# Six layers on one core: second x pair turned inside the first gate pass, routed product as a pipeline of single batches

### What does this kernel compute?

```python
x = x + self_attention(layernorm(x))
x = x + window_attention(layernorm(x), ctx)
x = x + lora_mixture(layernorm(x))
# fourth: sparse MLP
s = silu(h @ w_gate.T)                 # h = layernorm(x), I = 2752 columns
_, idx = top_k(-abs(s), I // 2)        # the smaller half of each row ...
s[idx] = 0                             # ... is set to zero
x = x + (s * (h @ w_up.T)) @ w_down.T
x = x + autocorrelation(layernorm(x), ctx)
# sixth: routed linear, 8 experts of rank 16
w = sparsemax(h @ W_router.T + b_router)
x = x + h @ W_base.T + b_base + einsum('bser,bse,ero->bso', h @ lora_A, w, lora_B)
```

### Which lines change?

In the sparse MLP x of pair 1 is turned after the second of the four steps of the first gate pass, into banks 0 to 3, and ScalarE copies it there. The first products of gate 1 now wait for the banks that gate 0 used last. VectorE and ScalarE do three counts of pair 0's search before the first sums and copies of gate 1. In the routed product the unit of the pipeline is one batch: x of the next batch is turned between the two halves of the base product, h is turned ahead of the second half, and the low-rank output follows it; the sum into x of batch b is done at the start of step b+1; loads are reordered, each with a semaphore of its own.

```diff
+SECOND_TURNED = 2
+COUNTS_FIRST = 3
...
                     if first:
+                        some(COUNTS_FIRST)
                         for q in range(STEPS):
                             gate_step(1, 1, q, lambda at: some(1))
...
                 for q in range(STEPS):
                     gate_p1(0, q)
                     silu(0, 0, q)
-                x_taken(1, 1)
+                    if q == SECOND_TURNED - 1:
+                        x_taken(1, 1, 0)
...
                         for q in range(STEPS):
-                            if not (first or second) and q == 0:
-                                some(1)
+                            if q == 0 and not second:
+                                some(COUNTS_FIRST if first else 1)
                             gate_p1(j + 1, q)
...
                         if m >= 4:
                             bank_free(j, m - 4, gate_first, gate_taken)
+                        elif isinstance(j, int) and j == 1:
+                            bank_free(0, LOADS_W - 4 + m, gate_first, gate_taken)
                         product(half, m // NP, m % NP, gate_load(j, m), gate_full)
+                        if isinstance(j, int) and j == 0 and m == NP * SECOND_TURNED - 1:
+                            turn_x(1, 0, start=True)
...
-                turn_x(0)
+                turn_x(0, start=True)
                 gate(0, 0)
-                turn_x(1, first=True)
...
 # routed product, SyncE
+                norm.load_one(sp, 0, 0)
+                sp.dma_start(ident[:, :], eye).then_inc(ident_loaded, 16)
+                sp.dma_start(wa[:, :, :], w_la.rearrange("(c p) n -> p c n", p=P)).then_inc(wa_loaded, 16)
+                sp.dma_start(br[:, :], b_router.to_broadcast([P, ROUTED])).then_inc(br_loaded, 16)
+                norm.load_one(sp, 0, 1)
                 load_columns(sp, wb, w_base, columns(D), wb_loaded)
+                sp.dma_start(wlb[:, :], w_lb).then_inc(wlb_loaded, 16)
+                sp.dma_start(bb[:, :], b_base.to_broadcast([P, D])).then_inc(bb_loaded, 16)
...
+                residual(0, 0)
+                def step(b, it, p, last):
+                    if not last:
+                        norm.load_one(sp, it + 1, p)
+                    if not is_first(b):
+                        store(it if p else it - 1, 1 - p)
+                    if not (last and p == 1):
+                        residual(it if p == 0 else it + 1, 1 - p)
...
 # routed product, VectorE
+                def step(b, it, p, last):
+                    if p == 1:
+                        add(it, 0, last)
+                    elif not is_first(b):
+                        add(it - 1, 1, False)
+                    route(b, it, p, at("h", it, p, last))
+                    if not last:
+                        norm.stats_one(v, it + 1, p)
+                        norm.apply_one(v, it + 1, p)
...
 # routed product, TensorE
+                pe.wait_ge(ident_loaded, 16)
+                turn_x(0, 0, banks.of(("xT",)))
+                pe.wait_ge(wa_loaded, 16)
+                def step(b, it, p, last):
+                    low_rank(b, p, at("h", it, p, last))
+                    base(p, 0, at("y0", it, p, last))
+                    if not (last and p == 1):
+                        turn_x(it if p == 0 else it + 1, 1 - p, at("xT", it, p, last))
+                    turn_h(b, p, at("hT", it, p, last))
+                    base(p, 1, at("y1", it, p, last))
+                    if is_first(b):
+                        pe.wait_ge(wlb_loaded, 16)
+                    pe.wait_ge(hT_ready, b + 1)
+                    for i in range(2):
+                        raised(p, i, at(f"y{i}", it, p, last))
+                each_batch(pe, step)
```

More of the change, by code:

```diff
@@ L1865, in _, with x_taken @@
             def _(act):
-                def x_taken(j, half):
+                def x_taken(j, half, bank=4):
                     for n, to in enumerate((A11, A12, A21, A22)):
                         act.wait_ge(x_turned, 4 * j + (n + 1))
-                        nc.scalar.activation(xT[:, half, to, :, :], PS[:, 4 + n, :].rearrange("p (c t) -> p c t", c=HC),
+                        nc.scalar.activation(xT[:, half, to, :, :], PS[:, bank + n, :].rearrange("p (c t) -> p c t", c=HC),
                                              ACT.Copy).then_inc(xT_ready, 1)
@@ L1963, in _, with turn_x @@
             def _(pe):
-                def turn_x(j, first=None):
+                def turn_x(j, bank=4, start=False):
                     for n in range(4):
@@ L1969, in turn_x @@
                             pe.wait_ge(norm.ready[p], j + 1)
[L1970 to L1974, removed]
+                        if not start:
+                            pe.wait_ge(sT_ready, len(TURNS) * (j - 2) + (EARLY + n + 1))
                         for c in range(4 * i, 4 * i + 4):
-                            last = nc.tensor.transpose(PS[:, 4 + n, (c % 4) * P:(c % 4 + 1) * P],
+                            last = nc.tensor.transpose(PS[:, bank + n, (c % 4) * P:(c % 4 + 1) * P],
                                                        norm.xn[:, p, c * P:(c + 1) * P], ident[:, :])
@@ L2459, in routed_linear @@
         norm = Norm(nc, sb, sem, slots, x_in)
-        loaded = sem("loaded")
+        ident_loaded = sem("ident_loaded")
+        wa_loaded = sem("wa_loaded")
+        br_loaded = sem("br_loaded")
+        bb_loaded = sem("bb_loaded")
+        wlb_loaded = sem("wlb_loaded")
         wb_loaded = [sem(f"wb_loaded{i}") for i in range(len(columns(D)))]
@@ L2465, in routed_linear, with uses, at @@
         biased = [sem(f"biased{p}") for p in range(2)]
-        xT_s = slots("xT")
-        h_s = slots("h")
-        hT_s = slots("hT")
+        xT_ready = sem("xT_ready")
+        h_ready = sem("h_ready")
+        hT_ready = sem("hT_ready")
         y_ready = [sem(f"y_ready{p}") for p in range(2)]
[L2471 to L2478, removed]
+        def uses(last):
+            found = []
+            for p in range(2):
+                found.append(((p, "h"), (5 * p,)))
+                found.append(((p, "y0"), (1 + 5 * p,)))
+                if not (last and p == 1):
+                    found.append(((p, "xT"), (2, 3)))
+                found.append(((p, "hT"), (5 * p,)))
+                found.append(((p, "y1"), (4 + 3 * p,)))
+            return found
+        banks = Banks(sem, "bank", 8, [(("xT",), (2, 3))], uses(False), uses(True))
+        full, free = banks.full, banks.free
+        def at(name, it, p, last):
+            return banks.of((p, name), it, last)
         with nc.Block() as block:
@@ L2483, in _ @@
             def _(sp):
-                sp.dma_start(ident[:, :], eye).then_inc(loaded, 16)
                 open_slots(sp, x_tile + norm.landed)
[L2486 to L2490, removed]
@@ L2491, in _ @@
-                load_columns(sp, wb, w_base, columns(D), wb_loaded)
[L2493 to L2501, removed]
@@ L2503, in _ @@
-                each_step(sp, body)
+                norm.load_one(sp, 0, 0)
[3 more added lines that the diff above has]
+                norm.load_one(sp, 0, 1)
+                load_columns(sp, wb, w_base, columns(D), wb_loaded)
+                sp.dma_start(wlb[:, :], w_lb).then_inc(wlb_loaded, 16)
@@ new lines, in _, with residual, store @@
+                sp.dma_start(bb[:, :], b_base.to_broadcast([P, D])).then_inc(bb_loaded, 16)
+                def residual(it, p):
+                    sp.wait_ge(x_tile[p].free, x_tile[p].turn(it))
+                    sp.dma_start(xr[:, p, :], rows(x_in, it, p)).then_inc(x_tile[p].full, 16)
+                def store(it, p):
+                    sp.wait_ge(y_ready[p], it + 1)
+                    sp.dma_start(rows(x_out, it, p), xr[:, p, :]).then_inc(x_tile[p].free, 16)
+                residual(0, 0)
@@ L2504, in _ @@
+                def step(b, it, p, last):
[5 more added lines that the diff above has]
+                        residual(it if p == 0 else it + 1, 1 - p)
+                each_batch(sp, step)
+                store(PAIRS - 1, 1)
                 for p in range(2):
@@ L2514, in _, with bias @@
                 norm.pool(pool, 0)
[L2515 to L2525, removed]
+                def bias(it, p):
+                    pool.wait_ge(x_tile[p].full, x_tile[p].turn(it))
+                    pool.tensor_tensor(xr[:, p, :], xr[:, p, :], bb[:, :], ALU.add).then_inc(biased[p], 1)
@@ L2527, in _ @@
+                pool.wait_ge(bb_loaded, 16)
+                bias(0, 0)
+                def step(b, it, p, last):
+                    if not last:
+                        pool.wait_ge(norm.var_ready[p], it + 2)
+                        norm_power(nc, norm.st[:, p, :], norm.nhalf[:, :]).then_inc(norm.rstd_ready[p], 1)
+                    if not (last and p == 1):
+                        bias(it if p == 0 else it + 1, 1 - p)
+                each_batch(pool, step)
             @block.vector
@@ L2528, in _ @@
             def _(v):
-                open_slots(v, bank)
```

(121 more changed lines are left out.)

### Where does the old version spend its time?

The page is one execution under the profiler, slowest core; times in us unless marked ns, Lnnn a source line. Parts: engine busy times, 40 slices in busy tenths (PEclk is TensorE's granted clock), DMA queues, the critical chain, the costliest instruction groups (busy, mean ns, idle before and its releaser), DMA issues. The chain is left out here.

```text
span 4697.1 us, 60086 instructions
## 1 busy us (share of the span) xinstructions
PE 4248.2 (90%) x19474; PEld 2376.8 (51%) x19474; DVE 2667.1 (57%) x6107; ACT 1833.7 (39%) x3507; POOL 353.3 (8%) x334
## 2 busy tenths in 40 slices
PE   8999997988887999979588999999999897997898
PEld 4554554666663444446345555555656453443444
DVE  4454553666562212228788776868787806887222
ACT  2343342655561000016476555646474502332000
POOL 0000000000001212210001010101011000000111
PEclk9999998999998999989799999999999998999999
DMA  3010101111113332268366777686958454443221
GB/s 132 28 40 27 40 27 44 55 56 55 56 37 139 145 145 115 110 249 301 100 215 218 230 255 260 216 293 198 314 196 295 159 201 137 134 147 113 107 76 67
DMA packets 167479, 673.31 MB, mean 143 GB/s; under 512 B 19410, under 2 KB 21331, under 8 KB 165203
## 3 DMA queue, kind: packets, MB, share of 16 engines
q1 hardware_dynamic: 167250, 670.36, 41.7%
HBM read 572.24 MB, written 72.88 MB: 137 GB/s over the span
## 5 line engine op out<-in xcount | busy, mean ns | idle before, releaser
L1987 PE MATMUL g_ps<-g_ring,g_xT 128*128 128x344 f32 x3584 | 1064.0, 459 | 70.4 <-ACT g_u L1874 19.8
L1987 PEld LDWEIGHTS g_ps<-g_ring,g_xT 128*128 128x128 f32 x3584 | 687.4, 193 | 438.7 <-issue 37.2
L2058 PE MATMUL g_ps<-g_ring,g_sT 128*128 128x512 f32 (+1 forms) x1408 | 610.7, 593 | 2.7 <-ACTq L1905 1.8
L1892 ACT ACTIVATE g_spare_act<-g_high,g_small 128x1504 bf16<-128x1504 uint16 x256 | 394.3, 1541 | 252.1 <-DVE g_small L1686 195.2
L1892 ACT ACTIVATE g_spare_act<-g_low,g_small 128x1504 bf16<-128x1504 uint16 x256 | 394.2, 1540 | 126.7 <-DVE g_small L1686 115.6
L2058 PEld LDWEIGHTS g_ps<-g_ring,g_sT 128*128 128x128 f32 (+1 forms) x1408 | 265.0, 190 | 336.0 <-issue 330.6
L1659 DVE TENSOR_SCALAR_CACHE_REDUCE g_spare<-g_low,g_small 128x1248 uint16<-128x1248 uint16 x256 | 376.8, 1509 | 15.6 <-issue 5.5
L1659 DVE TENSOR_SCALAR_CACHE_REDUCE g_spare<-g_high,g_small 128x1248 uint16<-128x1248 uint16 x256 | 376.4, 1508 | 2.5
L593 PE MATMUL a_ps<-a_wqkv,a_xT 128*128 128x512 f32 x768 | 337.6, 593 | 0.0
L1367 PE MATMUL m_ps<-m_wa,m_xT 128*128 128x512 f32 (+1 forms) x768 | 256.1, 494 | 12.4 <-ACTq L1340 12.4
L529 ACT ACTIVATE a_probs<-a_ps,a_nmax 128x128 f32<-128x128 f32 x512 | 181.3, 366 | 215.8 <-DVE a_nmax L438 207.6
(11 more groups left out here) (246 smaller groups left out, 5427.5 us busy)
## 6 DMA issues: line engine op xcount, KB each, us to landing
g_ring<-w_sums SPq DMA_DIRECT2D x256, 688.0 KB, 5.0
g_ring<-in_w_gu SPq DMA_DIRECT2D x192, 688.0 KB, 5.1
g_ring<-in_w_down SPq DMA_DIRECT2D x160, 512.0 KB, 3.6
m_blocks<-in_w_gu SPq DMA_DIRECT2D x16, 1376.0 KB, 9.1
w_sums<-m_sums SPq DMA_DIRECT2D x8, 2752.0 KB, 9.9
c_vf<-c_vf SPq DMA_DIRECT2D x64, 256.0 KB, 3.8
a_xn<-in_x SPq DMA_DIRECT2D x16, 512.0 KB, 4.0
a_xr<-in_x SPq DMA_DIRECT2D x16, 512.0 KB, 3.6
```

The costliest lines, as they stand in the source:

```text
L1892: nc.scalar.activation(spare_act[:, p, :], keys[:, p, DVE_COLS:I], ACT.Sign, scale=-1.0, bias=trial[:, p:p + 1], accum_out=signs[:, p:p + 1])
L1987: last = nc.tensor.matmul(PS[:, bank, 0:WIDE], xT[:, half, a, c, :], ring[:, slot, c * WIDE:(c + 1) * WIDE], start=(c == 0), stop=(c == HC ...
L2058: last = nc.tensor.matmul(PS[:, 2 * p + own, :], sT[0:q, p, c, :], ring[0:q, slot, h * BANK:(h + 1) * BANK], start=(c == 0), stop=(c == le ...
```

### How fast was the old version?

| | |
|---|---|
| time, median of 3 | 4707.01 us |
| profiled execution: its time / its span | 4699.14 / 4697.1 us |
| TensorE busy | 4248.2 us (90%) |
| VectorE busy | 2667.1 us (57%) |
| ScalarE busy | 1833.7 us (39%) |
| GpSimd busy | 353.3 us (8%) |
| mean granted TensorE clock | 0.966 |
| DMA | 673.31 MB, mean 143 GB/s |

### Did it help?

Change in run time: -1.2%.

The changed kernel takes 4647.36 us (median of 4 runs, 4642.41 to 4651.51) against 4701.91 us before (median of 4). The ratio is 0.9881, with a 95% interval of 0.9865 to 0.9896: 1.2% faster, some 55 us. The prediction was 4669 us with a range of 4652 to 4689, so the direction was right and the gain larger than forecast.

What follows compares the result with a forecast made beforehand. The prediction held that TensorE's waits set the end of both changed stretches. It took 13 us (sparse MLP) and 25 us (routed product) off 4707 us, giving 4669 us, range 4652 to 4689.

Steps and rivals of the forecast that it cites:

- The step that failed: Routed product: 28.5 us of 319 idle on TensorE at hand-overs to ScalarE and at drains; 25 us counted saved.
- The sparse MLP's term: Sparse MLP: 13 us off TensorE's 52.4 us wait for VectorE to finish pair 0's search.
- its split: Sparse MLP: 12 us from three counts in VectorE's idle time plus 2 us from earlier sums, less some for TensorE.
- The 2 us for the turn: Sparse MLP, gate 1: x turned inside the pass lets sums start at about 2117.5 instead of 2119.47.
- TensorE's stop of 6.55 us for a free PSUM bank: Sparse MLP: after four products TensorE has no bank free until ScalarE's counts are done; may restart at lower clock.
- The start of the routed product: Start of the stage: changes little, as the first pair's normalisation still waits for both tiles.
- The new wait that the prediction feared most: Routed product: one queue's store, residual load, bias and norm delay every batch, TensorE also losing its clock; about 4704 us.

### Why the gain was larger than predicted

**The main cause of the measured gain is the routed product: TensorE's stream of matmuls no longer stops.** With only the routed product changed the kernel took 4656.16 us against 4700.53, a ratio of 0.9911 (0.9895 to 0.9928); a batch takes 18.29 us instead of 21.14, and 15 to 16 such batches make the 44 us by which the routed product's work shrank (338.93 to 294.56 us).

**The step that failed was the size of this term: 25 us were predicted, 44 measured.** The prediction named the right mechanism, TensorE's stops at the hand-overs to ScalarE and at drains (a drain holds TensorE until the matmuls ahead of it have ended). But it took the idle time that the profile of the kernel before shows in the routed product, 28.5 us of 319, as all that the stops cost, and counted 25 us of it. The idle time was read rightly: 1.88 us per batch, and none of it is left. But TensorE's busy time for the same matmuls also fell, from 19.26 to 18.29 us per batch, at a granted clock of 1.00 in both; over the stage that is some 15 us that no idle time had shown. A group's row ends later than the point at which the next group starts when the stream isn't stopped: the low-rank output, with a row of 1.88 us, is followed after 1.72 us; with a stop behind it the next group started 2.2 to 2.7 us after it, of which 0.24 to 0.71 were shown as idle. This was measured from both sides. With only the drains put back into the changed kernel, where nothing waits for a round trip, a batch took 20.4 us, 2.1 more, and showed 1.1 us of idle; the kernel took 4677.25 us, 30 more. With only the old order put back, so that ScalarE's copies are waited for but no drain stands in between, a batch took 20.0 us, 1.74 more, and showed 1.2; the kernel took 4668.91 us, 22 more. Either kind of stop costs its idle time and 0.5 to 1.0 us per batch more that no idle row shows. The size is measured; that the rest is the refilling of the engine's pipeline is a reading, which no run here tests.

The Trainium skill says in "Perfetto Trace Analysis", section "Identifying the Most-Contended Engine", that the busy share of matmuls is no good measure of how near TensorE is to its limit, because they are pipelined, and that the share of peak arithmetic reached and the busy share of weight loads are to be used instead. The traces agree: matmuls were busy for 91% of a batch before (38.51 of 42.27 us), and yet the batch lost 13% of its time. The weight loads are busy 9.52 us per batch before and 9.63 after, and their share of the batch rises from 45% (19.05 of 42.27) to 53% (9.63 of 18.29), about as much as the batch became shorter.

**The sparse MLP's term was right in size, its split was not.** 13 us were predicted: 12 for three counts of the first pair's median search, done by VectorE while it waits for the second gate product, 2 for turning the second x pair inside the first gate pass, less a little for TensorE. From the first turn of x to the first turn of h the time fell from 275.09 to 261.14 us, and with only the sparse MLP changed the kernel took 4683.98 us, a ratio of 0.9964 (0.9954 to 0.9974). The reasoning was right that VectorE's search sets the end of this stretch, since TensorE still waits 40.8 us for it there, and that three counts in VectorE's idle time are worth about 12 us: with the counts kept and the turn undone the stretch took 261.35 us. The 2 us for the turn do not show: on top of the counts it adds nothing measurable (261.14 to 262.27 us with both), while without the counts it gave 264.8 us, 8 to 10 less than the 272.4 to 275.1 of the old code in two traces. TensorE's stop of 6.55 us for a free PSUM bank, which the prediction expected, occurs and costs nothing that shows: the stretch without it is as long.

**The start of the routed product** was to change little, and it did: from the start of the last product of the stage before to the first turn it grew from 25.30 to 26.96 us: the second x tile now lands about 6 us behind the first, and the first normalisation waits for both.

**The new wait that the prediction feared most did not come.** By it the loop of store, residual load, bias and normalisation on one queue would have held up every batch. TensorE had no idle time in 237.8 us, 13 batches.

With 43 us in place of 25 (44 less 1.7 for the later start) the sum would have been 4651 us from the time before that the prediction started from (4707 us, 3 runs), and 4646 from the median of four, 4701.91; measured were 4647.36.

### What carries over to other kernels?

Where a stage is bound by TensorE, read its cost from start to start of its groups and compare it with the same group in an unbroken stream; the idle column alone gave two thirds of what a stop cost here (1.88 of 2.85 us per batch). A stop is removed only when both its drain and its round trip go, as either alone left most of it (0.60 and 0.67 us behind the turn of h, 0.74 with both, 0.11 with neither): put independent matmuls between the hand-over and its use, and signal from the last matmul instead of a drain. Where two changes fill the same hole, each measured alone shows most of the gain (264.8 and 261.35 us, 261.14 to 262.27 with both), and one of them may be left out.

### What did the runs show that was not expected?

Drains of TensorE with no data to wait for are not free: at four places of a batch they cost 2.1 us together, against 1.74 us for the two round trips to ScalarE. The drain behind the low-rank output, at the end of the batch, was the dearest: 2.17 to 2.87 us to the next start instead of 1.72. The longest, 2.66 to 2.87 us, come every second batch, where a pass of the program's loop over pairs ends; without drains the same place takes 1.71 to 1.72 us every time. That the drain lays bare the loop's turn is a reading of this pattern.

Stages that no change touched vary between executions by as much as the sparse MLP's term: the sparse MLP began between 2023.4 and 2037.5 us in eight traces. The time of a single execution would not have measured 14 us; the stretch from its own start did, to within the 2.7 us by which two traces of the old code differ.
